# Moving the state chain of a chunked long convolution one slot ahead, with paired state instructions and reordered generation

### What is the reference?

```python
def reference(x, itok_B_8_3872, L0_cond_log_dt, L0_cond_C, L0_cond_log_A_real, L0_cond_A_imag, L0_cond_D):
    ...
    # x is (128, 128, 2048) float32: B, H, L
        mask = (jnp.arange(Lq) < length[:, None]).astype(u.dtype)
        u_m = u * mask[:, None, :]
        kernel = _get_kernel(log_dt, C, log_A_real, A_imag, Lq)   # (H, L), from N = 64 complex modes per channel
        n = 2 * Lq
        k_f = jnp.fft.rfft(kernel, n=n)
        u_f = jnp.fft.rfft(u_m, n=n)
        y = jnp.fft.irfft(u_f * k_f, n=n)[..., :Lq]
        y = y + u_m * D[:, None]
        return y * mask[:, None, :]
    x = x + _L0_cond_ref(x, itok_B_8_3872, ...)
    return x
```

### What does the change do?

The state that slot d + 1 reads is now made in slot d on ScalarE, VectorE and GpSimd (the first one of a step in slot 3 of the step before). The old and new state of one slot, which lie side by side, go through one add, one high part and one low part; scaling and rotating stay separate. The generation on GpSimd is shifted: the readout's products stand in slot 0 and its sum in slot 1, the powers of channel k + 4 in slots 2 and 3, and the tables of the next four channels in slot 1 instead of at the end of a step. The split of the readout matrix moves from slot 2 to the end of slot 1 on ScalarE, and ahead of the input split on VectorE. On TensorE the input transposes come first in each slot. The diff, cut:

```diff
+        def ahead(k, d):
+            if d == 3:
+                return [] if final(k) else [(k + 1, 0)]
+            return [(k, 0), (k, 1)] if first(k) and d == 0 else [(k, d + 1)]
+        def made(k, d):
+            p = [place(d, old) for old in handoffs(k, d)]
+            return slice(p[0], p[-1] + 1)
...
-            def matrices(h, r, quad):
-                for _ in outer(eng, prod, gen_step, h * 6 - 6, backward(r), X, r, AA - 1):
-                    yield
+            def powers(h, r):
+                yield from outer(eng, prod, gen_step, h * 6 - 6, backward(r), X, r, AA - 1)
+            def readout(h, r, quad):
                 eng.wait_ge(gen_step, h * 6 - 3)
                 eng.wait_ge(tables_ready, quad * 2 + 2)
-                for _ in outer(eng, prod, gen_step, h * 6 - 3, Qf[:, r % 2, :], XG, r, AA):
-                    yield
+                for part in outer(eng, prod, gen_step, h * 6 - 3, Qf[:, r % 2, :], XG, r, AA):
+                    if part == 0:
+                        yield
...
-                def next_state(d, old):
-                    n, p = rotation_no(k, d, old), place(d, old)
-                    eng.wait_ge(scaled, n + 1)
-                    eng.wait_ge(rotated, n * 2 + 2)
+                def next_states(k, d):
+                    p = slice(0, 1) if d == 0 else made(k, d)
+                    last = rotation_no(k, d, d == 0 or final(k))
+                    eng.wait_ge(scaled, last + 1)
+                    eng.wait_ge(rotated, last * 2 + 2)
                     eng.tensor_tensor(SF[:, p, :], Tr[:, p, :], Zr[:, p, :], ALU.add).then_inc(s_next, 1)
-                def state_lo(d, old):
-                    p = place(d, old)
-                    eng.wait_ge(s_hi, state_no(k, d, old) + 1)
+                def states_lo(k, d):
+                    p = made(k, d)
+                    eng.wait_ge(s_hi, y_no(k, d) + 1)
                     eng.tensor_tensor(S[:, p, 1, :], SF[:, p, :], S[:, p, 0, :].bitcast(F32), ALU.subtract).then_inc(s_split, 1)
                 if first(k):
                     arguments(1)
-                generated = iter(())
-                if exists(k, 3):
-                    if not first(k):
-                        eng.wait_ge(splits, group_no(k - 2, 4) + (SPLIT_CREDIT + 1))
-                    else:
-                        eng.wait_ge(splits, PROLOGUE_GROUPS.index((True, 0)) + (SPLIT_CREDIT + 1))
-                    quad = 0 if first(k) else QUADS - 1 if q is None else q if u == 0 else q + 1
-                    generated = matrices(k + 3, (u + 3) % UNROLL, quad)
+                quad = 0 if first(k) else QUADS - 1 if q is None else q if u == 0 else q + 1
+                if first(k):
+                    eng.wait_ge(splits, PROLOGUE_GROUPS.index((True, 0)) + (SPLIT_CREDIT + 1))
+                    for _ in powers(2, 2):
+                        pass
                 for d in range(4):
-                    for old in handoffs(k, d):
-                        if old or d > 0:
-                            next_state(d, old)
-                    next(generated, None)
-                    for old in handoffs(k, d):
-                        state_lo(d, old)
-                    if d < 2:
+                    for j, e in ahead(k, d):
+                        if handoffs(j, e) and not (first(j) and e == 0):
+                            next_states(j, e)
+                        if first(j) and e == 0:
+                            states_lo(j, e)
+                    if exists(k, 3) and d == 0:
+                        generated = readout(k + 3, (u + 3) % UNROLL, quad)
+                        next(generated)
+                    if exists(k, 4) and d == 2:
+                        eng.wait_ge(splits, PROLOGUE_GROUPS.index((True, 1)) + (SPLIT_CREDIT + 1) if first(k)
+                                    else group_no(k - 1, 4) + (SPLIT_CREDIT + 1))
+                        generated = powers(k + 4, u)
+                        next(generated)
+                    for j, e in ahead(k, d):
+                        if handoffs(j, e) and not (first(j) and e == 0):
+                            states_lo(j, e)
+                    if exists(k, 3) and d == 1:
                         next(generated, None)
-                    if d == 1:
-                        next(generated, None)
+                    if d == 1 and u == 0 and q is not None:
+                        tables(q + 1)
                     if d == 1 and u == 2 and q is not None:
                         arguments(q + 2)
-                if u == 0 and q is not None:
-                    tables(q + 1)
+                    if exists(k, 4) and d == 3:
+                        next(generated, None)
             each_step(eng, step)
...
+                def states_hi(k, d):
+                    places = made(k, d)
+                    if d == 0 and not final(k):
                         eng.wait_ge(s_first, k + 2)
-                    else:
-                        eng.wait_ge(s_next, rotation_no(k, d, old) + 1)
+                    if not (d == 0 and first(k)):
+                        eng.wait_ge(s_next, y_no(k, d))
                     if not first(k):
                         eng.wait_ge(y_ready, y_no(k, 0) + 1 if d == 3 else y_no(k - 1, d + 1) + 1)
-                    eng.activation(S[:, place(d, old), 0, :], SF[:, place(d, old), :], ACT.Copy).then_inc(s_hi, 1)
+                    eng.activation(S[:, places, 0, :], SF[:, places, :], ACT.Copy).then_inc(s_hi, 1)
                 if not first(k):
                     eng.wait_ge(y_ready, y_no(k - 1, 1) + 1)
                 for d in range(4):
-                    for old in handoffs(k, d):
-                        if old or d > 0:
-                            rotate(d, old)
+                    for j, e in ahead(k, d):
+                        for old in handoffs(j, e):
+                            if old or e > 0:
+                                rotate(j, (u + (d == 3)) % UNROLL, e, old)
+                        if first(j) and e == 0:
+                            states_hi(j, e)
                     if exists(k, 2):
                         for g in INPUT_GROUPS[d]:
                             split_hi(group_no(k, g), group_no(pk, g) % 2, u_hi(g, (u + 2) % UNROLL))
-                    if d == 2 and exists(k, 3):
+                    for j, e in ahead(k, d):
+                        if handoffs(j, e) and not (first(j) and e == 0):
+                            states_hi(j, e)
+                    if d == 1 and exists(k, 3):
                         if not first(k):
                             eng.wait_ge(y_ready, y_no(k - 1, 3) + 1)
                         q_hi_of(k + 3, (u + 3) % UNROLL)
-                    for old in handoffs(k, d):
-                        state_hi(d, old)
...
-                    for old in handoffs(k, d):
-                        if old or d > 0:
-                            scale(d, old)
-                        else:
-                            first_state()
+                    for j, e in ahead(k, d):
+                        for old in handoffs(j, e):
+                            if old or e > 0:
+                                scale(j, (u + (d == 3)) % UNROLL, e, old)
+                            else:
+                                first_state(j, (u + (d == 3)) % UNROLL)
                     if d > 0:
                         output(k, d - 1, y_no(k, d - 1))
-                    if d == 0 and u == 3 and q is not None:
+                    if d == 3 and u == 2 and q is not None:
                         decay_scalars(q + 1, slice(0, UNROLL - 1))
                     if d == 3 and u == 3 and q is not None:
                         decay_scalars(q + 1, slice(UNROLL - 1, UNROLL))
+                    if d == 2 and exists(k, 3):
+                        k_lo_of(k + 3, (u + 3) % UNROLL)
+                        q_lo_of((u + 3) % UNROLL)
                     if exists(k, 2):
                         for g in INPUT_GROUPS[d]:
                             u_lo(group_no(k, g), group_no(pk, g) % 2, g, (u + 2) % UNROLL)
-                    if d == 2 and exists(k, 3):
-                        k_lo_of(k + 3, (u + 3) % UNROLL)
-                        q_lo_of((u + 3) % UNROLL)
                     if d == 3 and exists(k, 3):
                         matrices_lo(group_no(k, 4), group_no(pk, 4) % 2, (u + 3) % UNROLL)
...
-                    s_k, s_d, s_old = source(k, d, old)
-                    eng.wait_ge(s_split, state_no(s_k, s_d, s_old) + 1)
+                    _, s_d, s_old = source(k, d, old)
+                    eng.wait_ge(s_split, y_no(k, d))
                     return state_product(ps_y[d % 2][:, half:half + CH], place(s_d, s_old), u if old else (u + 1) % UNROLL)
...
+                    input_groups(d)
                     eng.wait_ge(y_out, y_no(k, d) + 1)
                     if not first(k):
                         direct(d, True)
-                    if d == 0:
-                        input_groups(d)
```

(59 more changed lines are left out.)

### What did one profiled run look like?

How to read it: one execution, slowest core, us unless ns; L and a number is a source line. 1 busy time by engine, 2 the same in 40 slices (tenths; PEclk the granted TensorE clock), 3 DMA queues, 4 the chain that set the end, 5 groups by cost and what they waited for, 6 DMA issues and landing times.

```text
span 1786.3 us, 48909 instructions
## 1 busy us (share of the span) xinstructions
PE 1642.6 (92%) x12804; PEld 1573.5 (88%) x12804; DVE 1274.6 (71%) x3351; ACT 1365.2 (76%) x3605; POOL 1388.5 (78%) x2947
## 2 busy tenths in 40 slices
PE   3999999999999999999999999999999999999998
PEld 2889898888898898988988988988989889889888
DVE  6677776777776777767777767777677777677775
ACT  3777777778777777777777777777777777777776
POOL 4787787787788777878877887778788778878775
PEclk9999999999999999999999999999999999999999
DMA  2355555565455444545544554445455445545554
GB/s 88 117 183 167 179 175 176 179 174 176 167 185 181 170 173 177 184 162 185 177 174 161 189 186 161 182 171 182 161 186 184 165 167 185 183 161 185 171 180 155
DMA packets 81186, 306.60 MB, mean 172 GB/s; under 512 B 10897, under 2 KB 48402, under 8 KB 48530
## 3 DMA queue, kind: packets, MB, share of 16 engines
q1 hardware_dynamic: 81170, 306.42, 50.6%
HBM read 167.90 MB, written 138.48 MB: 172 GB/s over the span
## 4 chain that ended last, share of the span: by engine, by line
PE 24%; issue 21%; DVE 20%; POOL 15%; ACT 14%; DVEq 2%; DMA 2%; POOLq 1%; ACTq 1%; SPq 0%
PE ps_y L846 14%; POOL state_f L435 5%; ACT state_rotated L555 5%; DVE state_scaled L795 4%; PE ps_split L872 4%; DVE readout L723 4%; POOL state L440 4%; PE ps_old L846 2%; DVE u1lo L715 2%; ACT toeplitz_proj_k L516 2%; POOL readout_f L295 2%; POOL prod L291 2%; PE ps_new L846 2%; DVE u2lo L715 2%; DVE red L610 2%
## 5 line engine op out<-in xcount | busy, mean ns | idle before, releaser
L555 ACT ACTIVATE state_rotated<-state_f,lam 64x128 f32<-64x128 f32 x1536 | 614.6, 400 | 39.2
L435 POOL TENSOR_TENSOR state_f<-state_scaled,state_rotated 128x128 f32<-128x128 f32 x768 | 350.4, 471 | 242.8 <-DVE state_scaled L795 211.8
L440 POOL TENSOR_TENSOR state<-state_f,state 128x128 fp32r<-128x128 f32 x896 | 428.6, 497 | 104.4 <-ACT state L564 104.4
L846 PE MATMUL ps_y<-readout,state 128*128 128x256 f32 x2688 | 422.2, 288 | 1.7 <-POOL state L440 1.6
L564 ACT ACTIVATE state<-state_f 128x128 fp32r<-128x128 f32 x896 | 248.0, 306 | 202.4 <-POOL state_f L435 191.2
L846 PEld LDWEIGHTS ps_y<-readout,state 128*128 128x128 f32 x2688 | 371.1, 190 | 12.4 <-POOL state L440 2.2
L808 DVE COPY_PREDICATED x<-mask,ps_y 128x512 f32<-128x512 uint8 x508 | 373.6, 735 | 9.8 <-issue 3.5
L872 PE MATMUL ps_split<-ident,x 128*128 128x128 f32 x2048 | 312.6, 281 | 19.2 <-DVE toeplitz_proj_k L715 12.5
L872 PEld LDWEIGHTS ps_split<-ident,x 128*128 128x128 f32 x2048 | 218.6, 142 | 36.2 <-DVE toeplitz_proj_k L715 29.7
L846 PE MATMUL ps_y<-toeplitz_proj_k,u0hi 128*128 128x256 f32 (+1 forms) x1024 | 183.8, 272 | 0.8 <-DMA toeplitz_proj_k<-k_pad 0.8
L846 PE MATMUL ps_y<-toeplitz_proj_k,u3hi 128*128 128x256 f32 (+1 forms) x1024 | 183.4, 271 | 0.0
(11 more groups left out here) (172 smaller groups left out, 3696.9 us busy)
## 6 DMA issues: line engine op xcount, KB each, us to landing
x<-in_x SPq DMA_DIRECT2D x128, 1024.0 KB, 5.4
out<-x SPq DMA_DIRECT2D x127, 1024.0 KB, 4.4
toeplitz_proj_k<-k_pad SPq DMA_DIRECT2D x256, 128.0 KB, 4.1
k_pad<-toeplitz_proj_k SPq DMA_DIRECT2D x128, 32.0 KB, 2.0
out<-x SPq DMA_DIRECT2D x1, 640.0 KB, 4.6
out<-x SPq DMA_DIRECT2D x3, 128.0 KB, 2.2
c_in<-in_L_cond_C SPq DMA_DIRECT2D x1, 64.0 KB
k_pad<-zero SPq DMA_DIRECT2D x1, 64.0 KB, 11.4
```

Source lines behind the costliest of these rows:

```text
L435: eng.tensor_tensor(SF[:, p, :], Tr[:, p, :], Zr[:, p, :], ALU.add).then_inc(s_next, 1)
L440: eng.tensor_tensor(S[:, p, 1, :], SF[:, p, :], S[:, p, 0, :].bitcast(F32), ALU.subtract).then_inc(s_split, 1)
L555: eng.activation(Zr[half, p, :], SF[other, src, :], ACT.Copy, scale=lam[other, r, 1:2]).then_inc(rotated, 1)
L846: ins = eng.matmul(dst, lhs[i == 2], rhs[i == 1], start=first and i == 0, stop=i == 2, skip_group_check=True)
```

### How long did it take before?

| what | value |
|---|---|
| median of 3 runs | 1785.05 us (1784.86 to 1788.16) |
| the profiled execution: its own time, its span | 1788.03 us, 1786.3 us |
| granted TensorE clock | 0.999 of full speed |
| busy: PE, VectorE, ScalarE, GpSimd | 92%, 71%, 76%, 78% |
| rotate, 64 x 128 (L555) | mean 400 ns, 1536 times |
| state add, 128 x 128 (L435) | mean 471 ns, 768 times |
| state low part, 128 x 128 (L440) | mean 497 ns, 896 times |
| state high part, 128 x 128 (L564) | mean 306 ns, 896 times |
| readout matrices finished from 600 to 1200 us (L295) | 44, so a step is 600 / 44 = 13.6 us |

### What did the forecast say?

An in-order loop between ScalarE and GpSimd was taken to bound the step: 13.4 us plus about 0.5 for tables and sines, 13.9 to 14.0 against 13.6, times 128 steps, about 42 us more: 1826 us, range 1760 to 1875.

### What happened to the run time?

Slower: a run takes 8.3% more time than it did.

The changed kernel takes 1933.33 us (median of 4 runs, 1933.15 to 1934.04) against 1785.1 us before: a ratio of 1.0827, 95% interval 1.0808 to 1.0846, so it is slower by 148 us.

What follows compares the result with a forecast made beforehand.

Steps and rivals of the forecast that it cites:

- a loop of ScalarE and GpSimd: Making states and readout earlier turns a loose order into an in-order loop between these engines, expected to bound the step.
- ScalarE idle about 2.0 us for the readout: Slot 1: ScalarE has nothing to do until GpSimd makes the paired low part, readout sum and diagonal, about 2.0 us.
- TensorE's 0.75 us wait for the readout gone: TensorE's largest single wait, for the readout matrix's split, 0.75 us of each 13.6 us step, was expected to go.
- TensorE waiting instead at the second transposes of slot 0 for the matrices' split: Slot 0 on TensorE: it would wait at the second transposes for the matrices' split; no size given.
- The new plain step: ScalarE followed through one new step, slots 0 to 3, before the addition for tables and sines: 13.4 us.
- its four slots on ScalarE: Rotations, splits, high parts, copies and waits on ScalarE: 3.17, 5.7, 1.8 and 2.7 us for slots 0 to 3.
- the term for tables and sines: Tables on GpSimd, now in slot 1 ahead of an add, and sines on ScalarE: about 0.5 us on average, estimated.
- The rivals: Other causes tested: input transposes heading each slot expose TensorE to the matrices' split; GpSimd's tables in slot 1. No chances given.
- The prediction's own way to the other side: ScalarE's stalls fall in TensorE's slack, the 0.75 us wait goes without successor: about 1690 us; chance of faster 0.23.

### Why was the prediction right in direction and wrong in size?

The forecast was 1826 us, 1760 to 1875, and slower. Measured were 1933.3 us against 1785.1.

**The cause.** The kernel became slower because ScalarE now stands twice in each step for GpSimd, with copies queued behind the stops that other engines wait for. The state chain made ahead and the paired instructions do not cost the time by themselves: with two copies on ScalarE placed otherwise and all the rest of the change in place, the kernel took 1771.1 us, 0.9% below the kernel before. One is the copy of the readout matrix, which the change put behind a state copy whose low part GpSimd must make before it finishes the readout: 1.93 us of idle ScalarE in a plain step. With this copy alone put back the kernel took 1859.9 us, so undoing it gives back 73 of the 148 us. The other is the matrices' split. It stands behind a state copy that waits in both kernels (0.75 us in a plain step before, 0.84 after), but TensorE's wait for the split's low part grew from 4.7 to 62.0 us in 600. With this split alone moved ahead of the state copy the kernel took 1850.4 us. For this half the runs show a remedy, and not which part of the change made the old place dear; the kernel before was not run with the split moved.

**What held.** The prediction said that a loop of ScalarE and GpSimd would set the step, with ScalarE idle about 2.0 us for the readout, TensorE's 0.75 us wait for the readout gone, and TensorE waiting instead at the second transposes of slot 0 for the matrices' split. All four are borne out, the loop by the runs with the two copies moved. The new plain step was priced at 13.4 us and took 13.27. That was not luck: its four slots on ScalarE took 3.2, 5.7, 1.7 and 2.6 us in the trace, forecast at 3.17, 5.7, 1.8 and 2.7.

**What failed: the term for tables and sines.** The sum added about 0.5 us a step for the tables on GpSimd and the sines on ScalarE. After the change the three steps of four that carry table work are longer than the plain one by 1.32 (angle reduction), 1.64 (tables; 1.69 as a mean) and, at full clock, 1.80 us (sines), 1.19 us when spread over four steps. The 0.69 us that the term lacked are some 89 us over 129 steps, most of the 107 us by which the forecast was too low. This work is far from hidden: the sines keep ScalarE busy 1.9 us more than in a plain step, the tables GpSimd 3.0 and the angle reduction VectorE 3.1, so the sines lengthen their step almost in full and the other two by about half.

**What hid it: an average.** The new step, 13.4 and 0.5 us, was set against 13.6 us, the average step before. That average already held the same work: the plain step before took 12.55 us, and the steps with table work were longer by 1.67, 1.31 and 1.32, spread 1.07 us. Twice the 0.5 us could be read from the trace before. Like against like, the loss is 13.27 - 12.55 = 0.72 us in every step, about 93 us, and only 0.12 us, some 15 us, in the work on tables and sines.

**What was left out: TensorE's clock.** It was put at nothing. The granted clock stood at 0.999 before and at 0.964 after. In the step in which ScalarE computes sines, TensorE stood idle for up to 2.91 us, and after that matmuls of the same shape took 0.77 instead of 0.48 us; the granted clock from 941 to 948 us was 0.52, the lower of its two levels, 1.2 GHz, for nearly all of that stretch. Such steps took 15.07 us at a clock of 1.00 (one step here; in the run with the tables put back four, at 15.06), 15.9 at 0.89 and 17.2 at 0.80, on average 16.17: 1.10 us in each round of four, 0.28 us a step, by this estimate about 35 us. The Trainium skill, page "TensorE: Matmul & The Clock Gate", section "Part 1: The HAM clock gate", names two states of this clock, 1.2 and 2.4 GHz. The trace agrees, with 0.52 of full speed in that stretch and 1.00 in the plain step, in which TensorE had waited only 0.54 us. With both copies moved, TensorE's wait for the matrices' split shrank to at most 1.3 us from 600 to 1200 us, and the clock was 0.999 again.

**The sums.** Against the kernel before, the plain step, the table work and the clock, 93 + 15 + 35, make 143 of the 148 us. Against the forecast, 89 us for the table work and 35 for the clock, less 17 for a plain step priced 0.13 us too high, make the 107 us.

**The rivals.** With the input transposes put back behind the direct products the kernel took 1963.7 us, slower still, with plain steps unchanged at 13.29 us; TensorE's wait for the matrices' split fell from 62.0 to 15.1 us in 600, so that wait shows where TensorE stops and is not itself the loss. With the tables put back at the end of a step it took 1940.4 us. Neither alone is the cause. The prediction's own way to the other side, that ScalarE's stops fall where TensorE has slack and the kernel takes about 1690 us, did not come: TensorE's wait for the readout's split went, 33.2 us in 600, and the one for the matrices' split grew to 62.0.

**Why a wait costs the work behind it.** In one plain step the rotations of slot 2 had their state finished by GpSimd at 903.89 us, yet they started 3.2 us later, at 907.10, behind the stopped copy of the readout. The Trainium skill, page "TensorE: Matmul & The Clock Gate", section "Architectural detail: the array is 16× 32×32, not 1× 128×128", says that the queues of ScalarE and VectorE are strictly first in, first out, and GpSimd's for each of its cores. This trace agrees for ScalarE, with those 3.2 us.

**Still open.** With the readout's copy alone put back, some 53 of the 75 us that remain stand in the steps with tables (15.49 us on average against 13.86 before). In the fastest run that step is still 14.29 us, and ScalarE waits there 3.08 us for a state whose addition stands behind the tables on GpSimd. Another place for the tables was tried only with the readout's early copy in place. How much of the gain of the fastest run belongs to the earlier states, the pairs or the transposes was not separated.

### What carries over to other kernels?

Before an instruction is moved earlier on an engine that works in order, follow what it waits for back to that engine itself: if the producer first needs something this engine has just made, the move puts the round trip into every step. Put copies that another engine waits for ahead of the copies that merely wait. And when steps differ in work, compare a plain step with a plain step, and price the rest apart.

### What did the runs show of the hardware that was not expected?

Short waits were followed by a lower clock: of the 148 us, by the estimate above, about 35 came from steps in which TensorE's granted clock averaged 0.80 to 0.89 after it had waited up to 2.91 us, though it was busy for 88% of the span. Pairing two states in one instruction cost less than twice as much on both engines: 0.42 us for 128 x 256 against 0.31 for 128 x 128 on ScalarE, 0.74 against 0.46 on GpSimd.
